# Routing and row scatter by expert region inside stage 3 of a four-stage Perceiver layer, with the expert weights split there

## The chip, the cores and the metric

The kernel runs on one core of one Trainium2 chip. The metric is the device time of one execution in microseconds, the median of several runs. All times in the profile are of one profiled execution.

## The reference

The layer takes 128 sequences of 32 tokens, 4096 tokens of width 512. It computes three residual blocks: a cross attention to a context, a latent attention (MLA with rotary parts), and a feed-forward part with a shared expert and 8 routed experts, of which each token uses two.

```python
def _L0_ffn_ref(x, rms_weight, router_w, w_gate, w_up, w_down, sw_gate, sw_up, sw_down):
    h = _rmsnorm(x, rms_weight)
    ht = h.reshape(-1, d)                      # 4096 x 512
    logits = ht @ router_w                     # 4096 x 8
    probs = jax.nn.softmax(logits, axis=-1)
    topv, topi = jax.lax.top_k(probs, K)       # K = 2
    topv = topv / jnp.sum(topv, axis=-1, keepdims=True)
    w_dense = jnp.zeros((t, e), ht.dtype).at[jnp.arange(t)[:, None], topi].set(topv)
    g = jnp.einsum('td,edf->tef', ht, w_gate)  # F = 256
    u = jnp.einsum('td,edf->tef', ht, w_up)
    eo = jnp.einsum('tef,efd->ted', jax.nn.silu(g) * u, w_down)
    moe = jnp.einsum('te,ted->td', w_dense, eo)
    sh = jax.nn.silu(ht @ sw_gate) * (ht @ sw_up) @ sw_down
    return (moe + sh).reshape(b, s, d)
...
x = x + _L0_xattn_ref(_layernorm(x), ctx_512, ...)
x = x + _L0_attn_ref(_layernorm(x), ...)
x = x + _L0_ffn_ref(_layernorm(x), ...)
```

## The kernel before

Four stages run one after the other, with a barrier of all engines between them: `cross_attention`, `latent_scores`, `latent_values` (stage 3, from about 830 to 1435 us) and `experts` (stage 4, from there to the end). Tokens go in 32 tiles of 128 rows, four tiles to a group, eight groups. The order on each engine's queue is written out by hand: for every group a `body`, in it four tiles t, in each four quarters q; what an engine does in quarter (t, q) for the group before stands in its function `shared(g - 1, t, q)`. Every engine has its own such list, and they meet by semaphores.

In stage 3, PE multiplies the attention weights with the latents (`weighted`, L1831, one quarter of the next tile each) and the result with the output weights (`outputs`, 12 products of lines 114 to 116 per quarter). Between them stands the group before: in (1,0) `transposes` of the normalised rows (L1853), then the router's product and the shared expert up and down. ACT and DVE copy each quarter's sum out of PSUM as a high and a low part (`sum_high` L1579, `sum_low` L1689, into lv_oT), make the low part of the latents (L1684), and ACT in (0,3) `normalise` (L1588, four tiles into `front`), which waits for the store of the group before. DVE adds the residual (L1699, `add`), and the shared expert's result in (3,0) to (3,3) (`base`, L1750). GpSimd only copies x2 to the base buffer (`copy`, L1541), four times a group, after the base of the group before is stored. SP issues all loads and stores. The normalised rows go to DRAM as `h`, and the logits stay in SBUF.

Stage 4 begins with the loads of constants and of all expert weights. ACT scales each of the 8 gate and up blocks by the rms weight and rounds it (L2100, L2103), GpSimd subtracts for the low part (L2021). At the same time DVE finds the two best experts of all 32 tiles, counts with PE how many rows each expert has (L2295, L2296), gives each row a slot (L2186 to L2210), and builds one-hot matrices in 16 rounds (L2227 to L2234) from which PE makes the list of the token in each slot and its weight (L2300). The 8192 slots and what is lost by rounding each expert to whole tiles make NTE = 72 tiles. Per tile GpSimd gathers 128 rows by an indirect DMA (L2033, `ex_hs`), PE transposes them (L2314), ACT and DVE split them (L2110, L2255), PE multiplies up (L114 to L116 into ex_gu_ps, 12 products), ACT and DVE gate (L2117, L2260), PE transposes that (L2345) and multiplies down (L2334), ACT scales by the share (L2124, `ex_y`), and GpSimd adds the rows to the output by an indirect DMA (L2045). Every add waits for the landing of the one before, since two tiles can hold the same token. PE's order in a tile is: gated transposes of tile n-1, up of tile n, transposes of tile n+1, down of tile n-1. A register load reads the expert's number ahead of up and of down.

The constructor `Steps` gives a DVE instruction its own semaphore step and a wait for it, since each needs the result of the one before.

## Time and profile before

| | |
|---|---|
| median of 3 runs | 1958.58 us (1957.97 to 1958.67) |
| the profiled execution, its own time | 1951.65 us |
| its span | 1949.2 us |
| PE, DVE, ACT, GpSimd busy in the span | 90%, 51%, 41%, 28% |
| mean granted clock of PE | 0.956 |

The span runs from the first to the last instruction that the profiler saw; the profiled execution's own time lies 2.45 us above it. Busy times are of the engine's work alone; a wait on a semaphore is not in them. PE's busy time is modelled from its instructions, so that a busy PE is not PE at its peak.

### The profile page before, as it was taken

What the parts mean: (1) busy time and instruction counts of PE and PEld (TensorE: products, weight loads), DVE (VectorE), ACT (ScalarE), POOL (GpSimd) and SP (SyncE); (2) the same over time, 40 slices, a digit from 0 to 9 for tenths busy, and PEclk for the clock granted to TensorE, in tenths of its full rate; (3) what the DMA queues carried; (4) which work ended last, traced back from release to release, by engine and by line L of the source; (5) the groups of instructions that cost most, each with busy time, mean ns of one, the idle gap of its engine ahead of it and who ended that gap; (6) DMA issues with size and microseconds to landing.
All of it is one profiled execution on the core that took longest, in us unless ns stands there. A gap on an engine that the chain in (4) does not pass through costs nothing. (4 is left out here: it accounts for less than half of the span.)

```text
span 1949.2 us, 30192 instructions
## 1 busy us (share of the span) xinstructions
PE 1752.5 (90%) x9884; PEld 1328.4 (68%) x9885; DVE 999.7 (51%) x1988; ACT 792.0 (41%) x1442; POOL 543.6 (28%) x464
## 2 busy tenths in 40 slices
PE   6999997699999999579999999999833799999995
PEld 4777775577777777448888888888622566666663
DVE  5777774557777776754334334433359322223221
ACT  4776773445554455343233233232143132233221
POOL 6334331023433333400000000000024244444443
PEclk9999999799999999889999999999976899999998
DMA  5333321423333222574144234333151255554553
GB/s 192 106 113 113 117 109 61 136 71 114 113 88 94 89 89 77 169 203 116 49 125 125 58 108 125 103 82 106 43 226 72 60 91 93 96 96 90 94 94 63
DMA packets 109882, 203.19 MB, mean 104 GB/s; under 512 B 11152, under 2 KB 30352, under 8 KB 107408
## 3 DMA queue, kind: packets, MB, share of 16 engines
q1 hardware_dynamic: 93712, 164.90, 27.5%
q0 software_dynamic: 16128, 37.76, 10.6%
q8 instruction: 23, 0.38, 0.1%
q14 instruction: 19, 0.16, 0.0%
HBM read 122.40 MB, written 63.44 MB: 95 GB/s over the span
## 5 line engine op out<-in xcount | busy, mean ns | idle before, releaser
L1689 DVE TENSOR_TENSOR lv_oT<-lv_pv,lv_oT 128x512 fp32r<-128x512 f32 x128 | 88.2, 690 | 266.6 <-ACT lv_oT L1579 266.0
L1579 ACT CAST lv_oT<-lv_pv 128x512 fp32r<-128x512 f32 x128 | 75.1, 588 | 345.5 <-PE lv_pv L1831 345.5
L114 PE MATMUL lv_out<-lv_wvo,lv_oT 128*128 128x512 f32 x512 | 202.5, 396 | 0.0
L116 PE MATMUL lv_out<-lv_wvo,lv_oT 128*128 128x512 f32 x512 | 202.0, 395 | 0.0
L115 PE MATMUL lv_out<-lv_wvo,lv_oT 128*128 128x512 f32 x512 | 202.0, 394 | 0.0
L1541 POOL COPY front<-lv_x 128x512 f32<-128x512 f32 x32 | 18.5, 615 | 552.5 <-DMA out<-front 474.7
L2045 POOL DMA_INDIRECT out<-ex_y,ex_to_row x72 | 114.4, 1588 | 193.3 <-DMA out<-ex_y,ex_to_row 128.3
L2260 DVE TENSOR_TENSOR ex_gated<-ex_gu_ps,ex_gated 128x256 f32<-128x256 f32 x72 | 30.5, 424 | 222.1 <-ACT ex_gated L2117 222.1
L2334 PE MATMUL ex_y_ps<-ex_wd,ex_aT 128*128 x288 | 136.1, 595 | 1.4 <-issue 0.6
L114 PE MATMUL ex_gu_ps<-ex_wgu,ex_hT 128*128 x288 | 120.8, 419 | 11.1 <-issue 7.4
L116 PE MATMUL ex_gu_ps<-ex_wgu,ex_hT 128*128 x288 | 114.0, 396 | 0.0
L115 PE MATMUL ex_gu_ps<-ex_wgu,ex_hT 128*128 x288 | 113.5, 394 | 0.0
L115 PEld LDWEIGHTS lv_out<-lv_wvo,lv_oT 128*128 128x128 f32 x512 | 97.2, 190 | 22.1
L114 PEld LDWEIGHTS lv_out<-lv_wvo,lv_oT 128*128 128x128 f32 x512 | 97.2, 190 | 21.6 <-DVE lv_oT L1689 0.2
L116 PEld LDWEIGHTS lv_out<-lv_wvo,lv_oT 128*128 128x128 f32 x512 | 96.7, 189 | 21.9
L2124 ACT ACTIVATE ex_y<-ex_y_ps,ex_share 128x512 f32<-128x512 f32 x72 | 49.5, 688 | 125.4 <-DMA out<-ex_y,ex_to_row 65.6
L1140 DVE TENSOR_TENSOR ls_rot<-ls_ring,ls_const 128x512 f32<-128x512 f32 x128 | 79.3, 682 | 28.1 <-PE ls_ring L116 23.7
L854 POOL TENSOR_TENSOR ls_turned<-ls_rot 128x512 f32<-128x512 f32 x32 | 41.4, 1292 | 181.8 <-DVE ls_rot L1140 181.8
L2117 ACT ACTIVATE ex_gated<-ex_gu_ps 128x256 f32<-128x256 f32 x72 | 27.6, 383 | 155.9 <-PE ex_gu_ps L116 155.9
L2033 POOL DMA_INDIRECT ex_hs<-h,ex_from_row x72 | 72.0, 1001 | 32.9 <-issue 15.9
L381 ACT COPY xa_pT<-xa_pTc 32x512 f32<-32x512 f32 x128 | 79.0, 617 | 1.5
L114 PEld LDWEIGHTS ex_gu_ps<-ex_wgu,ex_hT 128*128 128x128 f32 x288 | 54.5, 189 | 33.6 <-issue 24.4
(310 smaller groups left out, 4375.1 us busy)
## 6 DMA issues: line engine op xcount, KB each, us to landing
lv_probs<-probs SPq DMA_DIRECT2D x96, 256.0 KB, 4.0
ls_qr<-ls_turned SPq DMA_DIRECT2D x128, 128.0 KB, 2.4
probs<-ls_parts SPq DMA_DIRECT2D x64, 256.0 KB, 2.3
front<-in_xT SPq DMA_DIRECT2D x8, 1024.0 KB, 5.5
front<-in_x SPq DMA_DIRECT2D x8, 1024.0 KB, 6.4
xa_xres<-in_x SPq DMA_DIRECT2D x8, 1024.0 KB, 5.0
front<-x SPq DMA_DIRECT2D x8, 1024.0 KB, 6.0
lv_xres<-x SPq DMA_DIRECT2D x8, 1024.0 KB, 8.0
```

The costliest lines, as they stand in the source:

```text
L114: nc.tensor.matmul(out, a[0], b[0], start=first, stop=False)
L115: nc.tensor.matmul(out, a[0], b[1], start=False, stop=False)
L116: return nc.tensor.matmul(out, a[1], b[0], start=False, stop=last)
L381: last = nc.scalar.copy(pT[rows, t, :, b * S:(b + 1) * S], pTc[rows, t % 2])
L854: nc.gpsimd.tensor_tensor(turned[i % 2][0][:, :], rot[0][:, :], rot[1][:, :], ALU.subtract)
L1140: last = nc.vector.tensor_tensor(rot[n][:, :].rearrange("p (b q) -> p b q", q=S), ring[1 + half][:, :].rearrange("p (b q) -> p b q", q=S), ...
L1579: nc.scalar.copy(oT[0][:, t % 2, :, b * S:(b + 1) * S], pv_ps[b % 2][:, :].rearrange("p (h q) -> p h q", h=NH)).then_inc(s["o_hi"], 1)
L1689: nc.vector.tensor_tensor(oT[1][part], pv_ps[b % 2][:, :].rearrange("p (h q) -> p h q", h=NH), oT[0][part].bitcast(F32), ALU.subtract).the ...
L2033: nc.gpsimd.indirect_dma_start(hs[:, i, :], None, h_dram, bass.IndirectOffsetOnAxis(ap=from_row[r][:, i:i + 1], axis=0)).then_inc(s[f"gath ...
L2045: nc.gpsimd.indirect_dma_start(out_dram, bass.IndirectOffsetOnAxis(ap=to_row[r][:, i:i + 1], axis=0), y[:, i % 2, :], None, compute_op=ALU ...
L2124: nc.scalar.activation(y[:, i % 2, :], y_ps[i % 2][:, :], ACT.Copy, scale=share[:, n:n + 1] if isinstance(n, int) else share[:, bass.ds(n, 1)]
L2334: last = nc.tensor.matmul(y_ps[i % 2][:, :], aT[:, i % 2, c, :], wd[:, bass.ds(e * FC + c, 1), :].rearrange("p a f -> p (a f)"), start=c = ...
```

## The change

Stage 3 now also chooses the experts and places the rows, group by group, and splits the expert weights.

- Every expert has a region of its own of 4096 + 128 rows in a DRAM tensor `hx`. `filled` carries, for each expert, the next free row. Per group DVE picks the two experts (`first_choice`, 6 steps in (2,2), and `second_choice`, 5 steps and 2 more operations in (2,3)), PE makes the ranks with two small fp32 products (`ranks`, in (3,1)), ACT takes a tanh of the lead (`leads`), and DVE gives slots (`slots`, 8 steps in (3,2)). Then GpSimd scatters the group's rows, 8 indirect DMAs (4 tiles, 2 experts) of 128 rows of 516 numbers: the 512 of the row, token number, first expert, and two numbers for the share. `normalise` of the next group waits for that scatter, in place of the store of h, which is gone.
- GpSimd splits the expert weights, one chunk of 128x512 for each tile: scale, copy (high), subtract (low), at the head of its work for the group, ahead of the scatter of the group before and of the base copies. Each chunk waits for the store of the one before. SP loads the chunks and stores both parts to DRAM (`wx`), waits in between, and reads the residual by tile instead of by group. The latents' buffer nf is single instead of double.
- At the end of stage 3, ACT issues the loads of the first two experts' weights, the last group's shared expert is written out in an order of its own, and ACT writes 8 blocks of empty rows behind the regions' ends.
- Stage 4 has a short table computation on DVE (which expert each tile has, where its rows begin, how many adds must have landed). ACT loads each tile's 128 rows in one block, with a register load for the address; GpSimd only adds. An add waits for the last but one, and for the last one only if that belongs to another expert or the tile is past the end. There are 71 tiles. SP loads the other experts' weights in turn, and PE waits for them by a register's value.

```diff
-NTE = T * TOPK // P + E
+NTE = T * TOPK // P + E - 1
+REGION = T + P
+HX = H + 4
...
+            def expert_store(g, t):
+                sp.wait_ge(s["wx_lo"], g * TG + t + 1)
+                settle(sp, s["settled_sp"])
+                dst = wx_dram[g] if isinstance(g, int) else wx_dram[bass.ds(g, 1)].rearrange("a p j c f -> p (a j) c f")
+                for j, part in enumerate((wx_high, wx_low[t % 2])):
+                    sp.dma_start(dst[:, j, t, :], part[:, :].bitcast(F32)).then_inc(s["wx_out"], 16)
...
             def body(g, back, ahead):
-                if back:
-                    residual(g)
                 tile_loads(g, 3)
-                if back:
-                    h_store(g - 1)
-                if ahead:
-                    for t in range(TG - 1):
-                        tile_loads(g + 1, t)
-                if back:
-                    base_store(g - 1)
+                for t in range(TG):
+                    if t > 0 and ahead:
+                        tile_loads(g + 1, t - 1)
+                    expert_store(g, t)
+                    if t == TG - 1 and back:
+                        base_store(g - 1)
+                    if t < 2:
+                        residual(g, t + 2)
+                    elif ahead:
+                        residual(g + 1, t - 2)
+                    if t < 2 or ahead:
+                        expert_next(g, t)
...
+            def expert_split(g, t):
+                raw = wx_low[t % 2]
+                pool.wait_ge(s[f"wx_in{t % 2}"], (g * 2 + t // 2 + 1) * 16)
+                if not (first(g) and t == 0):
+                    pool.wait_ge(s["wx_out"], (g * TG + t) * 32)
+                settle(pool, s["settled_pool"])
+                nc.gpsimd.tensor_scalar(raw[:, :].bitcast(F32), raw[:, :].bitcast(F32), rms_w[:, t:t + 1], None,
+                                        ALU.mult).then_inc(s["wx_hi"], 1)
...
+                nc.gpsimd.tensor_copy(wx_high[:, :], raw[:, :].bitcast(F32)).then_inc(s["wx_hi"], 1)
...
+                nc.gpsimd.tensor_tensor(raw[:, :], raw[:, :].bitcast(F32), wx_high[:, :].bitcast(F32),
+                                        ALU.subtract).then_inc(s["wx_lo"], 1)
...
+            def scatter(g):
+                pool.wait_ge(s["routed"], g + 2)
+                settle(pool, s["settled_pool"])
+                for t in range(TG):
+                    for k in range(TOPK):
+                        nc.gpsimd.indirect_dma_start(
+                            hx_dram, bass.IndirectOffsetOnAxis(ap=slot_i[:, k, t:t + 1], axis=0), h[:, t, :], None
+                        ).then_inc(s["scattered"], 16)
...
             pool.wait_ge(s["w_lo"], W_PARTS)
+            for t in range(TG):
+                expert_split(0, t)
             copy(0)
             with pool.Fori(1, G) as g:
+                for t in range(TG):
+                    expert_split(g, t)
+                scatter(g - 1)
                 copy(g)
+            scatter(G - 1)
+            pool.wait_ge(s["scattered"], G * TG * TOPK * 16)
...
-                act.wait_ge(s["h_out"], g * 16 + 16)
+                if first(g):
+                    act.wait_ge(s["w_lo"], W_PARTS)
+                else:
+                    act.wait_ge(s["scattered"], g * TG * TOPK * 16)
                 act.wait_ge(s["hT_mm"], g * TG + TG)
...
+            for e in range(SOON):
+                act.dma_start(slab[:, e].bitcast(F32), wx_dram[e]).then_inc(kept_sem[f"w_in{e}"], 16)
...
+            for e in range(E):
+                end = act.value_load(ends_i[0:1, e:e + 1], min_val=e * REGION, max_val=e * REGION + T)
+                act.dma_start(hx_dram[bass.ds(end, P), :], d["empty"]).then_inc(kept_sem["pad_rows"], 16)
...
+            def slots(g):
+                step = route_chain(g, 11)
+                dve.wait_ge(s["rank_mm"], g + 1)
+                rank, total = (small_bank(g)[:, a:a + TG * E].rearrange("p (t e) -> p t e", e=E) for a in (0, TG * E))
+                step(nc.vector.tensor_copy(filled[:, 0, :], filled[:, TG, :]))
+                for t in range(TG):
+                    step(nc.vector.tensor_tensor(filled[:, t + 1, :], filled[:, t, :], total[:, t, :], ALU.add))
...
+            def ranks(g):
+                pe.wait_ge(s["chosen"], g + 1)
...
+                nc.tensor.matmul(small_bank(g)[:, 0:TG * E], before, taken, start=True, stop=True)
+                nc.tensor.matmul(small_bank(g)[:, TG * E:2 * TG * E], ones[:, :], taken, start=True, stop=True).then_inc(s["rank_mm"], 1)
...
+            def add(k, i):
...
+                if not (first(k) and i < 2):
+                    pool.wait_ge(s[f"summed{i % 2}"], (k * (UE // 2) + i // 2) * 16)
+                if not (first(k) and i == 0):
+                    pool.wait_ge(s[f"summed{(i + 1) % 2}"], earlier)
...
+            def load(k, i):
+                n = k * UE + i
+                if not first(k):
+                    act.wait_ge(s["hT_mm"], n - UE + 1)
+                    act.wait_ge(s["shared"], n - UE + 1)
+                row = act.value_load(at(row_of, n), min_val=0, max_val=E * REGION)
+                act.dma_start(hs[:, i, :], hx_dram[bass.ds(row, P), :]).then_inc(s[f"loaded{i}"], 16)
...
             def up(n, i, e):
+                pe.wait_ge(s["w_ready"], e + 1)
                 pe.wait_ge(s["hT_lo"], n + 1)
```

## Rows read from the trace of the kernel before

**Rows 1.** The page's first part: busy time, share of the span, instructions.
```profile
PE 1752.5 (90%) x9884; PEld 1328.4 (68%) x9885; DVE 999.7 (51%) x1988; ACT 792.0 (41%) x1442; POOL 543.6 (28%) x464
```

**Rows 2.** Busy time by stretch: PE, PEld, DVE, ACT, POOL, granted clock, DMA share, GB/s.
```profile
865.00:1397.00 532.00, 531.99 (x2374) 433.48 (x2372) 213.58 (x419) 153.79 (x256) 16.17 (x28) 1.00 0.35 94
...
1436.00:1526.00 90.00, 24.50 (x133) 20.33 (x134) 78.02 (x126) 36.38 (x42) 39.33 (x14) 0.63 0.39 154
1526.00:1929.00 403.00, 389.32 (x1584) 261.14 (x1583) 110.80 (x216) 119.73 (x216) 186.16 (x174) 0.99 0.50 91
```

**Rows 3.** Timeline of stage 4's head: start, us, engine, line, tiles, idle before.
```profile
1449.79 0.17 DVE L2191 TENSOR_SCALAR ex_count<-ex_count 128x8 int32<-128x8 int32 x1
...
1454.61 4.44 DVE L2197 TENSOR_TENSOR ex_per<-ex_per 128x7 f32<-128x7 f32 x1
...
1481.44 0.42 DVE L2203 TENSOR_TENSOR ex_route<-ex_route,ex_count_ps 128x256 f32<-128x256 f32 x1
...
1450.02 35.82 POOL L2021 TENSOR_TENSOR ex_wgu<-ex_wgu 128x2048 fp32r<-128x2048 f32 x8 [13.78 <-ACT ex_wgu L2103]
...
1522.12 1.17 POOL L2033 DMA_INDIRECT ex_hs<-h,ex_from_row  x1 [0.98 <-POOL ex_from_row L2056]
1523.59 0.97 POOL L2033 DMA_INDIRECT ex_hs<-h,ex_from_row  x1 [0.30 <-issue]
...
1525.83 1.09 PE L2314 MATMUL ex_hT_ps<-ex_const,ex_hs 128*128 128x128 f32 x4 [7.12 <-DMA ex_hs<-h,ex_from_row]
```

**Rows 4.** Timeline of the tile loop: one late step, and a fast stretch's ends.
```profile
1699.91 0.60 PE L2314 MATMUL ex_hT_ps<-ex_const,ex_hs 128*128 128x128 f32 x4
...
1704.20 1.59 POOL L2045 DMA_INDIRECT out<-ex_y,ex_to_row  x1 [2.57 <-DMA out<-ex_y,ex_to_row]
...
1705.58 0.60 PE L2314 MATMUL ex_hT_ps<-ex_const,ex_hs 128*128 128x128 f32 x4
...
1706.09 1.00 POOL L2033 DMA_INDIRECT ex_hs<-h,ex_from_row  x1 [0.30 <-issue]
...
1749.80 0.60 PE L2314 MATMUL ex_hT_ps<-ex_const,ex_hs 128*128 128x128 f32 x4
...
1796.07 0.60 PE L2314 MATMUL ex_hT_ps<-ex_const,ex_hs 128*128 128x128 f32 x4
```

**Rows 5.** DMA issues of the whole span: count, size, median us from issue to landing.
```profile
out<-front SPq DMA_DIRECT2D x7, 1024.0 KB, 6.3
...
ex_hs<-h,ex_from_row POOLq DMA_INDIRECT x72, 4.1
out<-ex_y,ex_to_row POOLq DMA_INDIRECT x72, 4.7
...
x<-xa_xres SPq DMA_DIRECT2D x4, 256.0 KB, 2.0
```

**Rows 6.** Timeline of the end: PE's last products, GpSimd's last add.
```profile
1926.92 1.98 PE L2334 MATMUL ex_y_ps<-ex_wd,ex_aT 128*128 x4 [0.61 <-DVE ex_aT L2268]
...
1939.12 1.55 POOL L2045 DMA_INDIRECT out<-ex_y,ex_to_row  x1 [3.84 <-DMA out<-ex_y,ex_to_row]
```

**Rows 7.** Timeline of stage 3's last group on DVE and ACT.
```profile
1390.15 0.69 DVE L1750 TENSOR_TENSOR front<-lv_ring,front 128x512 f32<-128x512 f32 x1 [3.43 <-PE lv_ring L116]
...
1402.96 2.93 ACT L1588 ACTIVATE front<-lv_x,lv_nb,lv_rstd 128x512 f32<-128x512 f32 x4 [24.60 <-DVEq L1722]
```

**Rows 8.** Timeline of stage 3's start on SP and ACT.
```profile
849.32 0.35 SPq L1483 DMA_DIRECT2D front<-in_lv_Wgu  x1
...
854.09 0.62 ACT L1575 CAST lv_nkv<-lv_nf 96x512 fp32r<-96x512 f32 x1 [3.48 <-DMA lv_nf<-nkv]
```

**Rows 9.** Timeline of one group of stage 3: ACT's normalise, PE's transposes, GpSimd's copies.
```profile
1128.63 2.93 ACT L1588 ACTIVATE front<-lv_x,lv_nb,lv_rstd 128x512 f32<-128x512 f32 x4
...
1133.71 1.91 PE L1853 MATMUL lv_ring<-lv_ident,front 128*128 128x128 f32 x16
...
1195.52 2.28 POOL L1541 COPY front<-lv_x 128x512 f32<-128x512 f32 x4 [67.39 <-DMA out<-front]
```

More of the change, by code:

```diff
@@ L1394, in latent_values, with small_bank, at_last @@
     h, xb = front
-    hT = [sb(f"lv_hT{i}", [P, HC, GW], F32R) for i in range(2)]
+    h_rows = h[:, :, 0:H]
+    hT = [shared_room(HT + i * HC * GW, HC, GW) for i in range(2)]
     act_f = sb("lv_act", [P, FC, GW], F32)
     aT = [sb(f"lv_aT{i}", [P, FC, GW], F32R) for i in range(2)]
-    lgT = h[0:E, 0, :]
+    lgT = x2[0:E, TG - 1, :]
+    def small_bank(g):
+        return out_ps[0] if isinstance(g, int) and g == G - 1 else ring[0]
+    def at_last(g):
+        return isinstance(g, int) and g == G - 1
@@ L1805, in _ @@
             add(G - 1, TG - 1)
+            moments(G - 1, TG - 1)
+            variance(G - 1)
+            both_scales(G - 1)
+            h_low(G - 1)
+            router(G - 1)
+            first_choice(G - 1)
+            second_choice(G - 1)
+            gate(G - 1, 0)
+            slots(G - 1)
+            nc.vector.tensor_copy(ends_i[:, :], filled[:, TG, :]).then_inc(s["ends"], 1)
+            gate(G - 1, 1)
+            gated_low(G - 1, 0)
+            gated_low(G - 1, 1)
             for t in range(TG):
-                for q in range(BT):
-                    shared(G - 1, t, q)
+                base(G - 1, t)
         @block.tensor
@@ L2065, in turn @@
-            def turn(k, r, ahead):
-                if ahead:
-                    sources(k + 1, 1 - r)
-                    gather(k + 1, 0, 1 - r)
-                targets(k, r)
-                for i in range(UE):
-                    if ahead and i > 0:
-                        gather(k + 1, i, 1 - r)
-                    add(k, i, r)
-            pool.wait_ge(s["placed_all"], 1)
-            sources(0, 0)
-            for i in range(UE):
-                gather(0, i, 0)
-            turn(0, 0, True)
@@ L2237, in _ @@
-            tiles = const[:, C_COUNT:C_COUNT + NTE]
-            step(nc.vector.tensor_scalar(expert_f[:, :], tiles, start[:, 1:2], None, ALU.is_ge))
-            for k in range(2, E):
-                step(nc.vector.scalar_tensor_tensor(expert_f[:, :], tiles, start[:, k:k + 1], expert_f[:, :],
-                                                    ALU.is_ge, ALU.add))
-            step(nc.vector.tensor_copy(expert[:, :], expert_f[:, :]))
-            dve.wait_ge(s["placed"], TOPK * NT // PB)
-            placed, shares = place_ps[:, 0:NTE], place_ps[:, NTE:2 * NTE]
@@ L2246, in _, with by_tile @@
[L2246 to L2251 removed]
+            def by_tile(a):
+                return a.unsqueeze(1).broadcast_to([P, NTE, E])
```

639 lines of the change are left out of this document (331 added, 308 removed).

## The prediction

> **What bounds the kernel now.** I read the page first: TensorE (PE) is busy 90% of the span, GpSimd 28% [rows 1]. That is an average, so I cut the span at the borders of the stages that the change touches [rows 2]. Stage 3's loop (865 to 1397 us) has PE busy for 531.99 of 532 us: whatever is added to the other engines is free there until PE has to wait, and whatever is added to PE counts in full. From 1436 to 1526 us PE does 24.5 of 90 us: this is the routing at the head of stage 4. Then 72 expert tiles take 403 us, with PE at 97%, and after PE's last matmul (1928.9) 20.3 us pass without any [rows 6].
>
> The timeline of 1436 to 1526 us shows two chains [rows 3]. DVE's tiny steps of 128x4 or 128x8 elements take 4.4 us each for as long as GpSimd subtracts 128x2048 blocks (8 of them, 35.82 us). The same kind of step takes 0.17 us outside it, and two steps of 128x256 that read PSUM take 0.42 us in the middle of it. After that come the 16 rounds that place tokens, and the first gather, which lands 3.6 us after its issue. PE's first expert transpose starts at 1525.83.
>
> In the tile loop PE has two rhythms [rows 4]. Between 1749.80 and 1796.07 there are nine steps of the transposes of line 2314, 5.14 us each; between 1699.91 and 1705.58 there is one of 5.67, and there PE's up product starts 0.3 to 0.5 us later after the same work of DVE. I laid all 71 tile steps side by side. Late ones have GpSimd's gather starting 0.4 to 1.6 us behind the transposes; in the fast ones it starts later than 1.8 us or before. Over all tiles 71 steps take 392.9 us, the first 7.93, so the other 70 average 5.50 us. The adds to the output are a chain beside this, one in flight: 4.7 us to landing, and the next waits for it [rows 5]. That chain ends last: PE is finished at 1928.9, the last add is issued at 1939.12 [rows 6].
>
> **The sum, term by term, on the profiled execution (1951.65 us = span 1949.2 + 2.45).**
>
> 1. *Routing and weights leave the head of stage 4.* The gap is now 1525.83 - 1397.0 = 128.8 us [rows 2, 3]. After the change it consists of:
>  - PE ends the loop at 1397.0. The last normalise (ACT, now at 1402.96) has to wait for the scatter of group 6. Its slots come after DVE's third base sum (1390.15 + 0.69) [rows 7]: 8 steps at 0.2 us and the wait for the ranks, so 1393.1. One us for GpSimd to start (0.98 behind its copy in [rows 3]), then 8 indirect DMAs at the gathers' pitch of 1.27 us [rows 3]: the last is issued at 1403.0 and lands at about 1407 with the gathers' 4.1 us [rows 5]. So + 4 us.
>  - From normalise to the last slots, by the present rows: 8.9 us to the end of the router product, 2.8 for up, 0.4 logit transposes, then choices on DVE (13 steps, 2.6 us) hidden behind two ups of 2.8, ranks 0.8, slots 2.4: 21 us. The scatter of group 7: 1 + 8.9 + 4.1 = 14 us. Stage 4 starts at 1407 + 35.5 = 1442.5. The shared expert ends earlier (28.9 + about 1.2 us behind normalise), and so do ACT's eight stores of empty rows, if one costs under 1.5 us.
>  - The prelude: some 15 small DVE steps and six shifts (0.2 each with what lies between), four of 128x568 (0.75, from 0.42 for 256 and 0.68 for 512 elements), in all 7.5 us; then a register load, issue and landing of the first tile 3.1 us (landings of 2.0 to 2.4 us for 128 to 256 KB on the hardware queue [rows 5]). PE starts at 1453. The 4.4 us steps are gone because GpSimd has nothing to do there. The first experts' weights are issued at 1398 and had 27 us even at 154 GB/s [rows 2], so they don't decide.
>  Together 56.1 instead of 128.8 us: - 72.7.
> 2. *Stage 3 grows.* At its start three more DMAs stand ahead of the constants (0.43 us each, 1.3 us), and the single buffer nf puts SP behind DVE's first latents, so that lv_Wgu is issued near 855.7 instead of 849.32 and ACT gets to it some 4 us later; PE then waits for lv_oT of tile 1, whose copies stand behind that weight work on both engines, about 1.7 us, and 0.5 before. ACT is at the same time freed of its wait at 854.09 [rows 8]. I take + 2.5 (bounds 1 and 6). Ranks: two fp32 products with 128x128 weights per group, four records; a record of L2300 costs 0.25 us at 144 columns, of the transposes 0.11: 0.4 to 1.0 us, I take 0.7, seven times: + 5.
>  Choices and slots on DVE (19 steps, 4 us a group) lie in DVE's idle time of 1 to 4 us before each lv_oT [rows 9]; if that cover is gone, lv_oT comes late and PE's weighted product two steps on. The same for the scatter: by term 1 it lands about 10 to 11 us after a group's last PE work. The transposes of L1853 stand 65 products of 0.23 us behind the next group's start, so that began at 1118.7 and the scatter would be down at 1129.3, where normalise now starts at 1128.63 [rows 9]. PE comes to its transposes at 1133.71, where the first normalised tile has been there since 1129.4, and to the fourth at about 1135.0, where that has been there since 1131.6; so normalise may be 3.4 us late, and 1 us costs nothing. Behind normalise wait ACT's lv_oT copies and DVE's add; both have a slot of 3 us.
>  GpSimd's split is 12 passes of 128x512 a group. A copy is 0.57 us (four in 2.28), a two-input pass of 2048 columns 4.48 (35.82 / 8 [rows 3]), so 1.1 to 1.3 for 512, the scaling I take between: 3 us a tile, and GpSimd idles 67.4 of 69.7 us per group now [rows 9]. The next split waits for the stores of the one before, so they fall in the second quarter of each tile, and the DVE step that reads only SBUF (L1684) in the fourth. The exception is the first split, which runs at 10.3 to 13.6 us of a group and can meet L1684 at its eleventh; that is needed at the twelfth, and has 0.5 us left. Cost 0 to 0.5 us times 7; I take 0.
>  Stage 3: + 7.5, bounds + 4 and + 40.
> 3. *71 instead of 72 tiles:* - 5.5.
> 4. *Rhythm.* The gathers leave GpSimd; tiles are read in one block by ACT, whose register load and issue (0.42 us like SP's) fall where ACT idles, between hT and y. If the gather was the cause, 69 steps at 5.13: - 25.5. If anything else takes its place: 0. I can't separate the gather from the add before it, since both move together, and PE has one more wait on a register. I take 5.3: - 13.8.
> 5. *Tail.* Adds within an expert no longer wait for each other, so the lag is gone: PE's end, y 0.8, issue 1, landing 4.6, end 5.5 = 12 instead of 20.3 us: - 8.3.
>
> Sum: - 72.7 + 7.5 - 5.5 - 13.8 - 8.3 = - 92.8, so 1858.9 for the profiled execution. The median of the runs shown lies 6.9 us above its profiled one (1958.58 against 1951.65): 1865.8.
>
> **A rule against the change.** In [rows 3] a DVE step with SBUF operands lasts as long as GpSimd's pass, one with PSUM as a source doesn't. The Trainium skill (SBUF — State Buffer, "SBUF: two separate sides") says the same: the port pair of DVE and GpSimd is an exclusive lock for the whole instruction, held against DVE steps in a two-port mode or with two SBUF inputs. The trace agrees. What speaks against the change is in the rows alone: 96 more GpSimd passes in stage 3 could each hold a DVE step that reads only SBUF. As a mechanism of this kernel: four L1684 a group with 0.5 to 0.6 us of slack, each held by one two-input pass of up to 1.3 us, is 0.8 x 4 x 8 = 25 us, so 1891. That is a rival with 7% here; by my sum the passes miss them, and the sum stays.
>
> **The rivals.**
> - *The rhythm stays at 5.5* (ACT's loads or the adds delay the up product as the gathers did): 1865.8 + 13.8 = 1880. For it: late steps also have an add issued 1.2 to 1.5 us before the transposes, where it would be after the change. Against: in the fast stretch adds move from 0 to 3.6 us behind the transposes without effect. 20%; its opposite, 5.13, gives 1854, 25%.
> - *The scatter is later than 13.1 us into a group.* Row writes of 2064 bytes, beside 1 MB of base and the weights; 2.1 MB at half of the 244 GB/s that the 1 MB store shows past its 2 us start (6.3 us) would end at 19: 6 us of stall x 7 = 42, so 1908. 8%.
> - *Slower than before.* The eight scatters of a group aren't pipelined but run at one landing each. 8 x 4.1 = 33 us, ending 30 us into the group: 17 us x 7 = 119, so 1985. It decides from 13.3 us of stall per group on (93 / 7), that is a pitch of 3.2 us. Against it: gathers go at 1.27 us with 4.1 us to land. 3%.
> - *The head isn't shortened as said*: ACT's eight register loads and stores of empty rows cost 3 us each instead of 1.5, + 12 us: 1878. 7%.
>
> **How the numbers follow.** The forecast's own case (stage 3 hides, rhythm 5.2 to 5.4) has 30%, with the fast rhythm 25%; those two and the rivals of 20, 8, 7, 7 and 3% make 100. 1866 is the likeliest; the range 1842 to 1900 leaves out the late scatter and the unpipelined one. A change within 0.2% (4 us, what the runs can tell) would need the terms of stage 3 to eat nearly all the gain: 1%. Faster 0.96, slower 0.03.
>
> **What would show it.** First ex transposes 55 to 60 us behind the last lv_out product; no DVE step of 4 us in stage 4; transposes of line 2314's successor every 5.13 (gather to blame) or every 5.5; PE still at nearly 100% inside stage 3 with a group 0.7 us longer than 69.7; last add issued within 3 us of PE's end. Wrong if PE waits at the stage 3 transposes for ACT and ACT for the scatters, if probs tiles arrive late because SP stands at a weight store, or if ACT becomes late with hT in stage 4 behind its loads.

## The result, and the profile after

The changed kernel takes 1891.8 us, median of 4 runs (1888.39 to 1893.95), the kernel before beside it 1958.28: a ratio of 0.966 with the interval 0.964 to 0.967. That is 3.4% faster. The forecast of 1866 was 26 us too low, and the time lies inside its range. The profiled execution takes 1888.39 us, 63.3 less than the one of before (1951.65), where the sum had 92.8. The first gap is smaller than the second because the median lies 3.4 us above the profiled execution here, where the forecast took the 6.9 us of before. The page's first part, to be put beside [rows 1]:

```profile
PE 1721.0 (91%) x9762; PEld 1307.7 (69%) x9763; DVE 981.6 (52%) x2291; ACT 752.8 (40%) x1405; POOL 599.5 (32%) x505
```

Busy time by stretch, cut at the borders of the work, to be put beside [rows 2]: stage 3, its end up to the last normalise, the shared expert of group 7, the border of the stages, the head of stage 4, the tiles.

```profile
865.00:1410.00 545.00, 536.27 (x2390) 434.16 (x2390) 243.17 (x593) 154.65 (x264) 179.22 (x176) 1.00 0.51 149
1410.00:1429.00 19.00, 0.00 (x0) 0.00 (x0) 3.73 (x18) 0.70 (x1) 7.00 (x9) 0.58 0.91 349
1429.00:1461.00 32.00, 27.30 (x108) 21.72 (x108) 12.20 (x38) 7.34 (x14) 7.97 (x8) 0.82 0.24 80
1461.00:1474.60 13.60, 0.00 (x0) 0.00 (x0) 0.00 (x0) 0.00 (x0) 0.14 (x1) 0.62 0.55 200
1474.60:1491.70 17.10, 0.00 (x1) 0.04 (x1) 5.74 (x25) 0.00 (x0) 0.00 (x0) 0.50 0.95 376
1491.70:1872.20 380.50, 373.74 (x1562) 257.01 (x1562) 133.90 (x426) 116.26 (x212) 107.39 (x70) 0.99 0.61 124
```

PE was busy for 531.99 of 532 us in stage 3 and is now idle for 8.7 of 545. In the three stretches between 1410 and 1491.7 in which PE does next to nothing (19, 13.6 and 17.1 us) the DMA share is 0.91, 0.55 and 0.95. Most of this time is a wait for transfers, no longer for arithmetic. Two parts are not: from about 1468.3 to 1474.6 there is no traffic at all (run 9 says what stands there), and DVE's tables are busy for 5.74 us of the last stretch. PE's granted clock falls to 0.50 in these gaps, the lower of its two levels (1.2 GHz). PE stops at 1409.9, from 1414 on the clock is 0.50, and the first products behind the gap, from 1429.17, run at that level until about 1437; those behind 1491.70 do so until about 1497.

**Stage 3, one group.** The timeline, to be put beside [rows 9]: GpSimd's first and last scatter DMA, ACT's normalise (two of its four tiles), PE's transposes.

```profile
1120.33 1.05 POOL L1638 DMA_INDIRECT hx<-front,slot_i  x1 [6.63 <-DVE slot_i L1919]
...
1129.45 0.96 POOL L1638 DMA_INDIRECT hx<-front,slot_i  x1 [0.30 <-issue]
...
1136.88 1.52 ACT L1695 ACTIVATE front<-lv_x,lv_row 128x512 f32<-128x512 f32 x2 [4.43 <-DMA hx<-front,slot_i]
...
1137.95 1.23 PE L2046 MATMUL lv_ring<-square,front 128*128 128x128 f32 x8 [0.41 <-ACT front L1695]
```

The last scatter DMA is issued at 1129.45 and the rows are down 7.4 us later. ACT stood 4.43 us for them, PE stood for ACT. The waits of stage 3 (us in total, times, longest) say that this is every group but the first:

```profile
ACT front L1695 <- DMA hx<-front,slot_i: 28.6, 6, 5.7
DVE lv_x L1827 <- ACT front L1695: 25.4, 7, 5.1
...
PEld lv_ring L2046 <- issue: 8.0, 20, 1.0
...
PE lv_ring L2046 <- ACT front L1695: 3.7, 6, 1.4
PE lv_ring L128 <- DVE slab L1856: 2.9, 6, 0.5
```

From the first group's transposes (924.47) to the seventh's (1354.25) six groups take 429.8 us; before they took 418.7 (924.37 to 1343.05). That is 1.85 us more per group. The ranks are a small part of it, as PE's timeline shows (1402.36 to 1402.72, so 0.36 us):

```profile
1402.36 0.30 PE L2082 MATMUL lv_ring<-lv_chosen,square 128*128 128x32 f32 x2
1402.50 0.39 PE L2083 MATMUL lv_ring<-lv_chosen,lv_ones 128*128 128x32 f32 x2
1402.72 0.48 PE L128 MATMUL lv_out<-slab 128*128 128x512 f32 x1
...
1409.47 0.39 PE L130 MATMUL lv_out<-slab 128*128 128x512 f32 x1
```

**From the last lv_out product to the first expert transposes.** The timeline, to be put beside [rows 3] and [rows 7]:

```profile
1409.89 1.70 ACTq L1768 DMA_DIRECT2D slab<-wx  x2
1428.30 0.81 ACT L1695 ACTIVATE front<-lv_x,lv_row 128x512 f32<-128x512 f32 x1 [35.31 <-DMA hx<-front,slot_i]
...
1449.91 0.17 DVE L1919 CAST slot_i<-lv_mv 128x8 int32<-128x8 f32 x1
...
1455.38 5.92 SPq L1574 DMA_DIRECT2D out<-front  x4
...
1474.71 0.17 DVE L2327 TENSOR_TENSOR ex_per<-filled,table 128x8 f32<-128x8 f32 x1 [13.86 <-PEq L2493]
...
1481.65 3.52 ACTq L2280 DMA_DIRECT2D front<-hx  x4
...
1491.70 0.66 PE L2415 MATMUL ex_hT_ps<-square,front 128*128 128x128 f32 x2 [31.58 <-DMA front<-hx]
```

ACT issues 4 MB of expert weights at 1409.89, while GpSimd's scatter of group 6 is still being issued (1406.05 to 1415.96). The scatter is down at 1428.3. The first token tile, 258 KB, is issued at 1481.65 and needs 10 us, behind SP's weights. No DVE step in stage 4 takes 4 us any more. The gap is 1491.70 - 1409.86 = 81.8 us, against 128.8 before.

**The tile loop and its end.** GpSimd's adds at the start of the loop, with three of PE's transposes between them, and then the last five adds, to be put beside [rows 4, 6]:

```profile
1509.33 1.62 POOL L2263 DMA_INDIRECT out<-ex_y,ex_row_id  x1 [48.20 <-ACT ex_y L2302]
...
1519.71 0.60 PE L2415 MATMUL ex_hT_ps<-square,front 128*128 128x128 f32 x4
...
1520.90 0.15 DVE L2364 COPY ex_row_id<-front 128x1 uint32<-128x1 uint32 x1 [4.47 <-DMA out<-ex_y,ex_row_id]
1521.62 1.58 POOL L2263 DMA_INDIRECT out<-ex_y,ex_row_id  x1 [10.67 <-DMA out<-ex_y,ex_row_id]
...
1528.68 0.60 PE L2415 MATMUL ex_hT_ps<-square,front 128*128 128x128 f32 x4
...
1855.10 1.55 POOL L2263 DMA_INDIRECT out<-ex_y,ex_row_id  x1 [3.59 <-DMA out<-ex_y,ex_row_id]
1860.73 1.55 POOL L2263 DMA_INDIRECT out<-ex_y,ex_row_id  x1 [4.08 <-ACT ex_y L2302]
1866.34 1.55 POOL L2263 DMA_INDIRECT out<-ex_y,ex_row_id  x1 [4.06 <-DMA out<-ex_y,ex_row_id]
1871.90 1.55 POOL L2263 DMA_INDIRECT out<-ex_y,ex_row_id  x1 [4.01 <-DMA out<-ex_y,ex_row_id]
1877.47 1.55 POOL L2263 DMA_INDIRECT out<-ex_y,ex_row_id  x1 [4.02 <-DMA out<-ex_y,ex_row_id]
```

Three of four steps of the transposes take 5.14 us and the fourth 5.31. The exceptions are the first step (7.46), three near the sixth tile (8.97, 5.87 and 6.03) and one near the end (5.63). Near the sixth tile DVE stands 4.47 us for an add that was issued at 1509.33 and lands 11.5 us later, as SP's 16 MB of weights go by at 410 to 440 GB/s. Later adds land after 4.8 us. At the end adds follow each other at 5.6 us: behind the last whole tile each has to wait again for all earlier ones.

### The profile page after: what moved, and what is told of

Same layout as the page of the kernel before. It is cut to its first block and busy times, and to the rows that moved or that the text cites. A ratio compares the mean times of both kernels' runs of the same rounds, so it can differ in the third digit from the quotient of the medians.

```text
span 1886.7 us, 31862 instructions
## 1 busy us (share of the span) xinstructions
PE 1721.0 (91%) x9762; PEld 1307.7 (69%) x9763; DVE 981.6 (52%) x2291; ACT 752.8 (40%) x1405; POOL 599.5 (32%) x505
## 3 DMA queue, kind: packets, MB, share of 16 engines
q0 software_dynamic: 15344, 35.53, 10.2%
## 5 line engine op out<-in xcount | busy, mean ns | idle before, releaser
L1818 DVE TENSOR_TENSOR slab<-lv_pv,slab 128x512 fp32r<-128x512 f32 x128 | 88.1, 690 | 245.4 <-ACT slab L1683 243.7
L1683 ACT CAST slab<-lv_pv 128x512 fp32r<-128x512 f32 x128 | 74.9, 587 | 342.1 <-PE lv_pv L2022 342.1
L2263 POOL DMA_INDIRECT out<-ex_y,ex_row_id x71 | 110.2, 1552 | 307.7 <-ACT ex_y L2302 160.7
L128 PE MATMUL lv_out<-slab 128*128 128x512 f32 x512 | 202.1, 395 | 0.0
L129 PE MATMUL lv_out<-slab 128*128 128x512 f32 x512 | 201.2, 393 | 0.0
L130 PE MATMUL lv_out<-slab 128*128 128x512 f32 x512 | 200.8, 392 | 0.0
L1613 POOL TENSOR_SCALAR lv_wx_low<-lv_wx_low,lv_rms_w 128x512 f32<-128x512 f32 x32 | 50.1, 1566 | 297.6 <-DMA wx<-lv_wx_low 247.9
L128 PE MATMUL ex_gu_ps<-slab,ex_hT 128*128 x284 | 118.9, 419 | 3.8 <-DVE ex_hT L2373 2.9
L130 PE MATMUL ex_gu_ps<-slab,ex_hT 128*128 x284 | 112.4, 396 | 0.0
L129 PEld LDWEIGHTS lv_out<-slab 128*128 128x128 f32 x512 | 97.2, 190 | 21.2
L130 PEld LDWEIGHTS lv_out<-slab 128*128 128x128 f32 x512 | 96.8, 189 | 21.4
L129 PE MATMUL ex_gu_ps<-slab,ex_hT 128*128 x284 | 111.5, 393 | 0.0
L128 PEld LDWEIGHTS lv_out<-slab 128*128 128x128 f32 x512 | 97.4, 190 | 20.0
L1638 POOL DMA_INDIRECT hx<-front,slot_i x64 | 63.5, 993 | 109.3 <-DVE slot_i L1919 92.2
L873 POOL TENSOR_TENSOR ls_sc<-ls_sc,ls_max 128x512 f32<-128x512 f32 x32 | 33.6, 1048 | 130.9 <-DVE ls_max L1128 130.9
L2436 PEld LDWEIGHTS ex_y_ps<-ex_wd,ex_aT 128*128 128x128 f32 x284 | 48.8, 191 | 37.5 <-issue 37.4
```

The source lines that it names most:

```text
L128: nc.tensor.matmul(out, a[0], b[0], start=first, stop=False)
L129: nc.tensor.matmul(out, a[0], b[1], start=False, stop=False)
L130: return nc.tensor.matmul(out, a[1], b[0], start=False, stop=last)
L1613: nc.gpsimd.tensor_scalar(raw[:, :].bitcast(F32), raw[:, :].bitcast(F32), rms_w[:, t:t + 1], None, ALU.mult).then_inc(s["wx_hi"], 1)
L1638: nc.gpsimd.indirect_dma_start(hx_dram, bass.IndirectOffsetOnAxis(ap=slot_i[:, k, t:t + 1], axis=0), h[:, t, :], None).then_inc(s["scatter ...
L1683: nc.scalar.copy(oT[0][:, t % 2, :, b * S:(b + 1) * S], pv_ps[b % 2][:, :].rearrange("p (h q) -> p h q", h=NH)).then_inc(s["o_hi"], 1)
```

## The experiments

Ten kernels ran. The stages ahead of stage 3 vary from run to run: stage 3's first product stands anywhere between 850.4 and 860.6 us in these profiles. So each run is read by stretches of its own profile too: six groups of stage 3 (first to seventh transposes); the gap from the last lv_out product to the first expert transposes; the tile loop (first to last expert transposes). The ratios are to the kernel before, on the same chip.

| kernel | median us | ratio | six groups | gap | loop |
|---|---|---|---|---|---|
| before | 1958.3 | | 418.7 | 128.8 | 392.9 (71 steps) |
| changed | 1891.8 | 0.966 (0.964 to 0.967) | 429.8 | 81.8 | 370.3 (70 steps) |
| 1 slabs after normalise | 1884.9 | 0.962 (0.960 to 0.964) | 430.6 | 72.2 | 372.9 |
| 2 token tiles first | 1895.4 | 0.968 (0.966 to 0.970) | 430.6 | 73.7 | 381.9 |
| 3 early slots | 1871.3 | 0.956 (0.954 to 0.957) | 416.9 | 77.3 | 371.2 |
| 4 gather back | 1895.5 | 0.967 (0.966 to 0.969) | 431.2 | 83.3 | 372.4 |
| 5 serial adds | 1941.8 | 0.991 (0.989 to 0.994) | 431.5 | 84.0 | 412.6 |
| 6 serial adds and gather | 1953.5 (one run) | | 431.7 | 81.9 | 422.8 |
| 7 paced weights | 1884.9 | 0.961 (0.959 to 0.963) | 430.2 | 74.8 | 372.0 |
| 8 edits 1, 3, 7 | 1856.6 | 0.947 (0.945 to 0.949) | 416.9 | 62.3 | 370.9 |
| 9 late waits | 1892.1 | 0.965 (0.964 to 0.966) | 431.8 | 79.6 | 371.0 |
| 10 edits 1, 3, 7, 9 | 1854.4 | 0.945 (0.944 to 0.947) | 417.0 | 59.4 | 373.9 |

**1. Slabs after normalise.** On ACT, at the end of stage 3:

```diff
             act.wait_ge(s["out_mm"], NT)
+            normalise(G - 1)
             for e in range(SOON):
                 act.dma_start(slab[:, e].bitcast(F32), wx_dram[e]).then_inc(kept_sem[f"w_in{e}"], 16)
-            normalise(G - 1)
```

> ACT's two 2 MB weight loads stand behind the last normalise instead of ahead of it; nothing else is changed. In the changed kernel the scatter of group 6 has its last DMA issued at 1415.0 and the last normalise, which waits for it, starts at 1428.30, 18.4 us behind the last lv_out product (1409.9). Theory A, the 4 MB of weights in flight hold up the scatter's rows: normalise starts 8 to 12 us behind the last product and the kernel is 6 to 9 us faster than 1891.8, so 1883 to 1886. Theory B, eight scatters of 2 KB rows need 12 us to land whatever else moves: normalise stays at 18 us and the time stays at 1892, or becomes a few us worse because the weights come later.

Theory A. In this run the last lv_out product ends at 1415.0 and normalise starts 8.6 us later, where it was 18.4:

```profile
1423.55 0.81 ACT L1695 ACTIVATE front<-lv_x,lv_row 128x512 f32<-128x512 f32 x1 [25.42 <-DMA hx<-front,slot_i]
1423.65 0.89 ACTq L1769 DMA_DIRECT2D slab<-wx  x2
```

The weights were in good time all the same. The gap shrank by 9.6 us and the kernel by 7. So the 4 MB on ACT's queue held back GpSimd's scatter. The Trainium skill (DMA: Bandwidth & Descriptors, "Issuing engines are not separate DMA queues") says that transfers of all issuing engines run on the same 16 DMA engines and interleave; the trace agrees, with 18.4 us behind the weights and 8.6 us ahead of them.

**2. Token tiles first.** On SP in stage 4:

```diff
+            for i in range(UE):
+                sp.wait_ge(s[f"loaded{i}"], 16)
             expert_loads(SOON)
```

> In stage 4 SP issues the 2.5 MB of the third expert only when the first four token tiles have landed. In the changed kernel the first tile is issued at 1481.65 and PE has it at 1491.70, 10 us, behind 3.5 MB of weights at 420 to 440 GB/s. Theory A, queueing behind the weights: the first tile is there 3 to 4 us after its issue, the kernel is 5 to 7 us faster than 1891.8, so 1885 to 1887. Theory B, a first read of fresh rows is slow by itself: stays at 10 us and 1892. The one slow step of the tile loop (8.97 us at the sixth tile) is a late add behind weight loads; it should stay in either case, perhaps at another tile.

Theory A for the first tile: issued at 1484.30, used at 1487.10, so 2.8 us instead of 10. Theory A's total missed. The kernel did not become faster, it lost 3.6 us, because the same weights now fall on the first adds. Two adds in a row land late in place of one:

```profile
1507.28 1.62 POOL L2265 DMA_INDIRECT out<-ex_y,ex_row_id  x1 [43.69 <-ACT ex_y L2304]
1520.80 1.58 POOL L2265 DMA_INDIRECT out<-ex_y,ex_row_id  x1 [11.91 <-DMA out<-ex_y,ex_row_id]
1531.56 1.55 POOL L2265 DMA_INDIRECT out<-ex_y,ex_row_id  x1 [9.18 <-DMA out<-ex_y,ex_row_id]
```

Three steps take 9.93, 10.75 and 8.69 us and the loop is 11.6 us longer: 8.1 won in the gap, 11.6 given back.

**3. Early slots.** DVE's slots and PE's ranks stand one quarter tile (4.4 us) earlier in the hand-written order (first DVE's, then PE's):

```diff
                     base(g, 1)
+                    slots(g)
                 elif (t, q) == (3, 2):
                     base(g, 2)
-                    slots(g)
...
                     shared_down(g, 1)
+                    ranks(g)
                 elif (t, q) == (3, 1):
                     shared_down(g, 2)
-                    ranks(g)
```

> Ranks and slots of a group run one quarter tile earlier (4.4 us), so its scatter too; the head of stage 4 is unchanged. In the changed kernel a group of stage 3 takes 71.8 us between its transposes, before 69.78. Theory A, ACT's normalise waits for the scatter to land, and PE for ACT's normalised rows at the transposes: a group falls back to 70.1 (69.78 plus 0.36 for the ranks), normalise waits no more, seven groups give back about 11 us and the last normalise starts some 4 us earlier, so 1876 to 1881. Theory B, the added 2 us are the ranks, the weight traffic or GpSimd's passes beside DVE: a group stays at 71.8, and only the 4 us at the last normalise are won, 1888.

Theory A, and more than it said: 20.5 us. A group now takes 69.48 us, less than the 69.78 of before, although the ranks are in it. The six groups give 12.9 of the 20.5 us and the gap 4.5; the rest lies outside them. Busy time by stretch, then ACT's normalise and PE's transposes of two groups, without a wait of PE ahead of the transposes:

```profile
861.00:1394.50 533.50, 532.48 (x2412) 438.27 (x2410) 249.97 (x596) 160.24 (x273) 180.88 (x179) 1.00 0.54 156
```

```profile
1132.13 1.03 PE L2046 MATMUL lv_ring<-square,front 128*128 128x128 f32 x8
...
1197.08 1.52 ACT L1695 ACTIVATE front<-lv_x,lv_row 128x512 f32<-128x512 f32 x2 [0.40 <-DMA hx<-front,slot_i]
...
1201.61 1.14 PE L2046 MATMUL lv_ring<-square,front 128*128 128x128 f32 x9
```

GpSimd does the same passes and the same stores here, and PE is idle for 1 of 533.5 us. ACT still waits for scatters, but for 6.5 us in six groups instead of 28.6. So the extra time of the groups was the late scatter alone; passes, stores and routing steps are covered.

**4. Gather back.** GpSimd issues one more indirect DMA per tile, into a buffer that nobody reads:

```diff
+                pool.wait_ge(s["shared"], n + 1)
+                if not (first(k) and i < 2):
+                    pool.wait_ge(s[f"spare{i % 2}"], (k * (UE // 2) + i // 2) * 16)
+                settle(pool, s["settled"])
+                nc.gpsimd.indirect_dma_start(
+                    spare[:, i % 2, :], None, wx_rows, bass.IndirectOffsetOnAxis(ap=row_id[:, i:i + 1], axis=0)
+                ).then_inc(s[f"spare{i % 2}"], 16)
```

> The changed kernel with one more indirect DMA by GpSimd per tile of stage 4: a gather of 128 rows of 2 KB into a spare buffer that nobody reads, issued between two adds as the gathers of the kernel before were. Theory A, those gathers on GpSimd gave the kernel before its 5.5 us rhythm: the steps of the transposes go from 5.14 (5.31 every fourth) back to about 5.5, and the kernel is 16 to 25 us slower, 1908 to 1917. Theory B, the rhythm came from something else, as index copies on GpSimd or the order of adds: steps stay at 5.14 to 5.31, 1892 to 1896.

Theory B: steps of 5.14 and 5.29 as without it, loop + 2.1 us. One reservation: most of these gathers start 1.8 to 3.0 us behind the transposes, and the late steps of before had theirs 0.4 to 1.6 us behind, so that phase was not hit. The trace of before shows that the phase of the add counts and not that of the gather (terms 3 and 4 below).

**5. Serial adds.** Every add waits for all earlier ones:

```diff
-            nc.vector.scalar_tensor_tensor(adds_before[:, :], alike[:, :], -16.0, adds_full,
+            nc.vector.scalar_tensor_tensor(adds_before[:, :], alike[:, :], 0.0, adds_full,
```

> The changed kernel, but every add to the output waits for all earlier ones, as in the kernel before. In the kernel before the 72 adds follow each other at 5.58 us (1542.6 to 1939.12), never faster, while PE's steps vary from 5.13 to 5.8. Theory A, that serial chain was the bound of the tile loop and its rhythm: adds at 5.5 to 5.6, PE first at 5.14 with the adds falling behind, then held back to the same 5.5; the kernel ends 70 x 5.57 plus about 9.5 us behind its first add (1509.3), so 1905 to 1913. Theory B, the rhythm was made by something else that went with the gathers: PE stays at 5.15 to 5.31 and the end moves by the tail alone, 1892 to 1898.

Theory A, but the price is 50 us, three times what was expected. GpSimd's adds:

```profile
1696.44 1.55 POOL L2263 DMA_INDIRECT out<-ex_y,ex_row_id  x1 [4.36 <-DMA out<-ex_y,ex_row_id]
1702.18 1.55 POOL L2263 DMA_INDIRECT out<-ex_y,ex_row_id  x1 [4.18 <-DMA out<-ex_y,ex_row_id]
1708.06 1.55 POOL L2263 DMA_INDIRECT out<-ex_y,ex_row_id  x1 [4.33 <-DMA out<-ex_y,ex_row_id]
```

From the ninth tile on each add stands 21.5 to 23.5 us behind its tile's transposes, and PE's steps follow the adds: median 5.86 us. An add costs 1.55 us of issue and some 4.3 until the next may go. Of the 50 us the loop has 42.3. The expected 5.57 was the pitch of the kernel before (5.58). Within this loop an add of the chain is 5.87, and behind the last token load 5.66; what makes it longer than before is not shown.

**6. Serial adds and gather.** Both edits, one run.

> Serial adds and the spare gather behind each of them, so GpSimd's order in the tile loop is that of the kernel before. Theory A (serial chain): the same time as serial adds alone within 5 us, adds at 5.5 to 5.6. Theory B (the gathers and adds together take PE's time): slower than serial adds alone by 10 us or more, steps of 5.6 and above. The first part of the loop shows whether PE is held at 5.5 at once, with a constant lag of the adds (15.4 us behind the transposes in the kernel before), or only when the lag has grown.

Between the two: loop 10.2 us longer than with serial adds alone (422.8 against 412.6), of which the two slowest steps near the sixth tile, 10.18 and 9.69 against 7.55 and 7.47, are 4.9. The rest is about 0.1 us per tile. PE was not held at 5.5 at once: its first steps took 5.12 to 5.34 us, and it followed the adds only from the sixth tile on, when the weights had delayed them to 31 us; from the eighth tile on they lay some 23 us back.

**7. Paced weights.** In stage 4 SP loads experts 2 to 7 in pieces, bound to PE's progress:

```diff
-            expert_loads(SOON)
...
+                        if piece % 2 == 0:
+                            sp.wait_ge(s["hT_mm"], piece // 2 + 1)
+                        sp.dma_start(slab[:, e, j, c, :].bitcast(F32), wx_dram[e][:, j, c, :]).then_inc(s[f"w_in{e}"], 16)
+                        piece += 1
```

> In stage 4 the weights of experts 2 to 7 (2.5 MB each) come in pieces of 256 KB, two for each tile that PE has begun, instead of as fast as the queues take them (some 30 us at 410 to 440 GB/s). Theory A, the slow steps near the sixth tile (8.97, 5.87 and 6.03 us in the changed kernel; 9.93, 10.75 and 8.69 with the token tiles first) are adds that land late behind weights (11.5 us instead of 4): first tile 3 us after its load instead of 10, no step over 6 us beside the first, the 70 steps take 362 to 365 us instead of 370.3; the kernel is 11 to 16 us faster than 1891.8, so 1876 to 1881. Theory B, they come from the start of the loop itself (the first gathers of rows and adds): the steps stay slow and only the 7 us at the first tile may be won, 1885.

Half of it. The first tile is there 2.9 us after its load (1485.66 to 1488.58), and this time the 7 us stay. The three slow steps are gone, but five of 6.0 to 7.2 us are spread over the first 23 tiles, and the loop is no shorter (372.0). The adds of the first 21 tiles land 4.7 to 8.1 us after their issue, the next ones after 4.6 to 4.9. So the weights cost the loop 5 to 7 us whether they come at once or in pieces of 256 KB.

**8. Edits 1, 3 and 7.**

> Slots a quarter tile earlier, ACT's two weight loads behind the last normalise, and paced weights in stage 4, together. If the three losses are separate they add: from 1891.8 by 20.5 us (early slots, measured), 7 us (loads behind normalise, measured), 11 to 16 us (paced): 1849 to 1854. If one is hidden by another, for instance because the weights of the first two experts now come too late for the first up product, the sum stays above 1857.

1856.6 us. The three measured gains add to 20.5 + 6.9 + 6.9 = 34.3, which would be 1857.5: the three losses are separate.

**9. Late waits.** The end of stage 3 waits for neither base stores nor scatter. Stage 4 does (the last two lines: GpSimd ahead of its first add, ACT ahead of its first token load), and SP stores half of the empty rows:

```diff
-            sp.wait_ge(s["base_out"], (G + TG) * 16)
...
-            pool.wait_ge(s["scattered"], G * TG * TOPK * 16)
...
+            pool.wait_ge(s["base_out"], (G + TG) * 16)
...
+            act.wait_ge(s["scattered"], G * TG * TOPK * 16)
```

> The changed kernel, but the end of stage 3 waits neither for the stores of the base rows nor for the scatter of group 7; stage 4 waits for them where it needs them (the scatter ahead of the first token load, the base rows ahead of the first add), and half of the eight stores of empty rows go by SP. In the changed kernel PE ends the shared expert at 1460.8, the last DMA ends near 1468.2, and DVE's first table step starts at 1474.71. Theory A, those last transfers hold stage 4 back: its tables start 4 to 6 us behind PE's end, about 1465, so 8 to 10 us earlier, and the kernel is as much faster than 1891.8, 1882 to 1884. Theory B, the scatter of group 7 is what counts, as in the forecast: the first load waits for it anyway, tables start earlier but the first load only 0 to 3 us, 1889 to 1892.

Neither theory. Stage 4's tables do not start early at all: PE ends at 1471.6, SP and GpSimd issue their last DMA by 1474.0, and DVE starts at 1484.44. Busy time by stretch, the last three numbers being clock, DMA share and GB/s:

```profile
1474.00:1480.00 6.00, 0.00 (x0) 0.00 (x0) 0.00 (x0) 0.00 (x0) 0.01 (x1) 0.51 1.00 390
1480.00:1484.40 4.40, 0.00 (x0) 0.00 (x0) 0.00 (x0) 0.00 (x0) 0.00 (x0) 0.50 0.08 29
```

The next stage starts some 4 us after the last DMA traffic, although no wait in the kernel's text asks for that. What ends last is GpSimd's DRAIN, an instruction at the end of the stage; the other engines are through with theirs and meet it at the barrier. Its row in the changed kernel and in this run (duration in ns, start):

```profile
L1497 POOLq DRAIN  x1: 5292/5292/5292, 1468.3 to 1468.3; - x1
```

```profile
L1498 POOLq DRAIN  x1: 16455/16455/16455, 1466.9 to 1466.9; - x1
```

In the changed kernel it stands from 1468.32, when GpSimd's wait for the last scatter ends, to 1473.61, and 1.1 us of barrier follow. It takes 5.29 us in runs 1 to 8 too. Here the wait for the scatter is gone and the DRAIN ends at 1483.36, 9.35 us after GpSimd's last issue. In the kernel before it took 1.63 us and stood at 1400.31, far ahead of the border. So taking out the wait gave nothing here, as the DRAIN ended last either way. Why it takes so long behind the scatters is open. The gap is 2.2 us shorter, the time unchanged.

**10. All four edits.**

> All edits together: slots a quarter tile earlier, weight loads behind the last normalise, paced weights in stage 4, and the late waits. If late waits act in addition, the version with three edits (1856.6) becomes 8 to 10 us faster: 1846 to 1849. If the scatter of group 7 then decides, 0 to 3 us: 1854 to 1857.

1854.4 us, 2.2 below kernel 8, within the error of both. This is the fastest version: 2% faster than the changed kernel, 5.5% faster than the one before.

## Why the prediction was right or wrong

The sum against the profiled executions:

| term | forecast | measured | from |
|---|---|---|---|
| stages 1 and 2 (not touched) | 0 | - 3.9 | SP's first DMA of stage 3, 830.54 to 826.61 |
| 1 gap | - 72.7 | - 47.0 | 128.8 to 81.8 |
| 2 stage 3 | + 7.5 | + 16.8 | 566.5 to 583.3 us up to the last product |
| 3, 4 one tile less, rhythm | - 19.3 | - 22.6 | 392.9 to 370.3 |
| 5 tail | - 8.3 | - 6.5 | 32.9 to 26.4 behind the last transposes |
| sum | - 92.8 | - 63.2 | |

**Term 1 is the step that failed**, by 25.7 us, though its mechanism (routing and weights leave the head) held. The prediction had 55 to 60 us for this gap among its signs; it is 81.8. Its five parts, forecast and measured: last product to normalise 10 and 18.4; normalise to the last slots 21 and 21.8; from there to the start of stage 4 14 and 24.6; tables 7.5 and 6.2; first token tile 3.1 and 10.8. (The forecast's parts add to 55.6; its 56.1 has half a us more in the place of 21 + 14.) Arithmetic was priced well and transfers were not. "The first experts' weights are issued at 1398 and had 27 us", I wrote, and asked only if they come in time, not what they hold up. Run 1 shows 9.8 of the 18.4 us at normalise to be theirs, runs 2 and 7 some 7 us at the first tile. At the border I let stage 4 start when the scatter of group 7 is down, 14 us behind the last slots. It is down after 18.1 (about 1468.2), beside the base rows and ACT's stores of empty rows, which are issued up to 1466.4. And I put nothing for the border itself: some 2 us before (no traffic after 1434, GpSimd's first step at 1435.57), 6.4 now (1468.3 to 1474.71), of which 5.29 are GpSimd's DRAIN. The rival with the empty rows (1.9 us each, not 3) was the wrong place for the right suspicion.

**Term 2** was mis-sized, + 16.8 instead of + 7.5. Its start cost 4.0 us, of which the wait for DVE's copies that I named is 2.02; the ranks 0.36 us a group instead of 0.7. What was missing is the scatter. "The scatter would be down at 1129.3" was 10.6 us into the group, and I had put the limit at 13.1. Counted from the same point (15 us ahead of transposes that don't wait, here 1122.5) it is down at 14.4, and ACT waits in every group but the first. The prediction had named this as a sign of being wrong: PE waits at the transposes for ACT, and ACT for the scatters. I took 4.1 us to landing from gathers; beside base rows, weights and probs the last scatter DMA needs 7.4 from its issue (1129.45 to 1136.88). This is my own rival of a late scatter (42 us, 8%) in small: 1.85 us a group instead of 6. Run 3 shows it by taking it away.

**Terms 3 and 4** came out near the forecast for a reason that I did not have. I put the 5.5 us rhythm to the gather and could not separate it from the add. Run 4 gave the gathers back and PE's steps stayed. Run 5 made the adds serial again and the steps went to 5.86, at the chain's pitch. The rows for it were there: all 72 adds of before follow each other at 5.58 on average (1542.6 to 1939.12), in the fast stretch of [rows 4] too, where only the lag grew from 15 to 22 us. I had named this chain and seen that it "ends last", and then priced it as a tail of 8.3 us. It set the end of the whole loop: the sum of rhythm and tail is what the change gave back, 22 forecast without the tile and 24 measured.

How the adds reach PE stands in the trace of before, though neither PE nor ACT waits for an add in its first 37 tiles. Ahead of each up product PE reads the expert's number into a register (duration in ns, start). First in the late step of [rows 4], then at the start of its fast stretch:

```profile
L2350 PEldq TENSOR_LOAD <-ex_expert x1: 952/952/952, 1701.1 to 1701.1; - x1
```

```profile
L2350 PEldq TENSOR_LOAD <-ex_expert x1: 307/307/307, 1751.1 to 1751.1; - x1
```

The first load starts 2.4 us behind an add's issue (1698.72), the second 1.7 us (1749.37). In the whole loop the 57 loads that start 2.15 to 2.9 us behind an add take 0.57 to 1.01 us, and all end 3.2 to 3.3 us behind it; the others take 0.30 but for a few just outside that range. In all 45 late steps of tiles 4 to 58 the up product then starts 3.8 to 4.0 us behind the add. In run 5 it starts 4.0 us behind the add as well (median of 59 tiles). So PE cannot run ahead of the adds: its step takes their pitch, at a lag of 15.4 us. It got free when two adds came late (by 0.9 and 0.3 us, tiles 38 and 40), and was held again when the lag had grown by a step. The gather is not what counts. Every fourth one comes some 0.7 us later, and the up product still follows the add. And at 1749.80 the gather stands 1.46 us behind the transposes, a place that the prediction calls late, in a step of 5.13; there the add is only 0.43 us ahead of them. In the changed kernel almost all adds are issued 0 to 1 us behind the transposes, where the load ahead of the up product keeps its 0.30 us. The step of 5.63 near its end has the add 1.28 us ahead, and a load of 0.90. These are readings of the traces; no run took the register load away, and what in an add holds it is open.

**Term 5**: PE's end to the end of the span is 14.5 us instead of 12 (20.3 before). The last add is issued 5.3 us behind PE's end, where the sum had 1.8. The lag is not gone, since the last adds are serial again and stand 4 us each for the one before. A kernel without that was not tried, as the rows of empty tiles would then be added to twice at a time.

**The rule against the change** had 7%, as a rival in which GpSimd's 96 passes hold DVE. The passes are slower than I took (multiply 1.57 us, copy 0.61, subtract 1.29; 3.5 us a tile instead of 3), and still DVE's steps kept their length: L1813, the successor of L1684, took 0.68 us in all but 2 of 32. Those two show the lock at work, beside a row copy of GpSimd, on DVE and then on GpSimd:

```profile
1061.42 1.11 DVE L1813 TENSOR_TENSOR lv_nkv<-lv_nf,lv_nkv 32x512 fp32r<-32x512 f32 x1
```

```profile
1061.38 2.74 POOL L1630 COPY front<-lv_x 128x512 f32<-128x512 f32 x4 [2.75 <-DMA out<-front]
```

The DVE step is 0.43 us longer and the four copies take 2.74 us instead of the 2.28 of [rows 9]. The Trainium skill (SBUF — State Buffer, "SBUF: two separate sides") has the shared port pair as a lock that works both ways. The trace agrees. Its price on DVE was 0.9 us in all, off the path.

## What to carry to other kernels

Price a moved transfer by what it holds up, not only by when it is needed: 4 MB of weights issued early cost 9.8 us at a scatter, and moving 2.5 MB away from the first token tile gave 8 us there and took 11.6 back in the loop. Where a chain of dependent DMAs has a constant pitch near the loop's own, divide its span by its count before looking for anything else: 5.58 us an add was the loop. An engine can be tied to such a chain without a semaphore, here by a register load, and the lag between the two tells. And where an order is written by hand, try moving a producer by one slot: a quarter tile was worth 20 us.

## What the runs showed of the hardware

- An indirect DMA of 128 rows of 2 KB: 1.0 us of issue for a scatter, 1.55 for an add, a pitch of 1.27 in a row. A chain of adds that wait for each other goes at 5.58 us in the kernel before and at 5.87 in the loop of run 5.
- PE's load of one number into a register takes 0.30 us. One that starts 2.15 to 2.9 us behind the issue of an indirect add takes 0.57 to 1.01 and ends 3.2 to 3.3 behind it (57 loads of the kernel before). The changed kernel has 34 such loads, of up to 0.98 us, but nearly all ahead of the down product, in steps of 5.15.
- With the queues full (410 to 440 GB/s) a small transfer waits for the large ones whatever engine issued it: a 258 KB tile 10.0 us instead of 2.8 (run 2), an add 11.5 instead of 4.8, the last scatter ahead of normalise 13.3 instead of 3.4 (run 1).
- GpSimd's DRAIN at the end of a stage holds all engines: 5.29 us behind scatters that have landed (changed kernel, runs 1 to 8), up to 9.35 us after the last issue where nothing waited for them (run 9), 1.63 us where GpSimd had only copied (before). With 1.1 us of barrier the next stage starts 4 to 6 us after the last DMA traffic.
- PE's products in stage 3 are 0.66 us a group quicker than before once nothing waits (69.48 us with 0.36 of ranks, against 69.78). Operands lie at other addresses in the changed kernel; no run separates that.
